# First token group normalised by VectorE, late constants moved behind the fifth group, three query banks

## The diff under test

- Group 0 of layer 0 is normalised by VectorE, as (x - mean) * rstd, tile by tile, between the moments of groups 1 and 2; GpSimd leaves out the shift of that group. Its transposes go into banks 0 and 1, two tiles each, and ScalarE copies each half. The values and queries of the first half are multiplied as soon as it is there.
- The late constants are loaded by the SP queue, behind group 4 of x. Their seven casts are spread over groups 1 to 4, between the copy of the values and the copy of the next transposes.
- Queries and keys use banks 4, 5 and 3 in turn, where they used 4 and 5; the counts of the routing move from bank 3 to bank 1.
- TensorE's dummy matmuls at the start are fewer (2 + 1 + 1 behind the weights' transposes, where there were 3 + 7 + 4).

```diff
--- before.py
+++ after.py
@@ -285,17 +285,20 @@
         nc.gpsimd.tensor_tensor(ve[n][:, :], mv[n][:, :, 1], eps4[:, :], ALU.add).then_inc(ve_ready[layer], 1)
         pool.wait_ge(ve_ready[layer], g + 1)
         nc.gpsimd.tensor_tensor(rstd[n][:, :], ve[n][:, :], mhalf[:, :], ALU.pow).then_inc(rstd_part[layer], 1)
+        if layer == 0 and g == 0:
+            return
+        n_shift = g + layer
         pool.wait_ge(rstd_part[layer], g + 1)
         nc.gpsimd.tensor_tensor(minus[n][:, :], mv[n][:, :, 0], rstd[n][:, :], ALU.mult).then_inc(shift_part[layer], 1)
-        pool.wait_ge(shift_part[layer], g + 1)
+        pool.wait_ge(shift_part[layer], n_shift)
         nc.gpsimd.tensor_tensor(shift[n][:, :], zero4[:, :], minus[n][:, :], ALU.subtract).then_inc(rstd_ready[layer], 1)
 
     def normalise(act, layer, g, lo=0, hi=GT):
         n = g % NB
-        act.wait_ge(rstd_ready[layer], g + 1)
+        act.wait_ge(rstd_ready[layer], g + layer)
         if g >= NB:
             if layer == 0:
-                act.wait_ge(xT_ps, g - NB + 1)
+                act.wait_ge(xT_ps, g - NB + 2)
                 act.wait_ge(xn_saved[n], g // NB * 16)
             else:
                 act.wait_ge(xT2_ps, g - NB + 1)
@@ -306,15 +309,28 @@
             last.then_inc(xn_ready[layer], 1)
 
 
+    def normalise_first(v):
+        v.wait_ge(rstd_part[0], 1)
+        for k in range(GT):
+            nc.vector.tensor_scalar(xn[0][:, k, :], x_sb[:, k, :], mv[0][:, k, 0:1], rstd[0][:, k:k + 1],
+                                    ALU.subtract, ALU.mult).then_inc(xn_ready[0], 1)
+
     def keep_warm(n, bank=2):
         for _ in range(n):
             nc.tensor.matmul(ps[bank], zeros_bf[:, :], zeros_bf[:, :].unsqueeze(1).broadcast_to([P, 4, P]),
                              start=True, stop=True)
 
+    def xT_first(pe):
+        for h in range(2):
+            for t in range(2):
+                pe.wait_ge(xn_ready[0], 2 * h + t + 1)
+                last = nc.tensor.transpose(ps[h][:, t * P:(t + 1) * P], xn[0][:, 2 * h + t, :], ident)
+            last.then_inc(xT_ps, 1)
+            keep_warm(1)
+
     def xT_tensor(pe, g, p):
-        pe.wait_ge(xn_ready[0], g + 1)
-        if from_(g, 2):
-            pe.wait_ge(xT_ready, g - 1)
+        pe.wait_ge(xn_ready[0], g + GT)
+        pe.wait_ge(xT_ready, max(g, 2))
         for k in range(GT):
             last = nc.tensor.transpose(ps[p][:, k * P:(k + 1) * P], xn[g % NB][:, k, :], ident)
         last.then_inc(xT_ps, 1)
@@ -325,26 +341,38 @@
 
     def values1_tensor(pe, g, p):
 
-        pe.wait_ge(xT_ready, g + 1)
         for h in range(2):
-            if g:
-                pe.wait_ge(v_raw, g * 2 + h - 1)
-            for t in range(2):
-                last = nc.tensor.matmul(ps[6 + h][:, t * NV:(t + 1) * NV], xT[p][:, 2 * h + t, :], w_in[:, 2 * D:NQ],
-                                        start=True, stop=True)
-            last.then_inc(v_ps, 1)
+            values1_half(pe, g, h, p)
+
+    def values1_half(pe, g, h, p):
+        pe.wait_ge(xT_ready, g + 2 if g else h + 1)
+        if g:
+            pe.wait_ge(v_raw, g * 2 + h - 1)
+        for t in range(2):
+            last = nc.tensor.matmul(ps[6 + h][:, t * NV:(t + 1) * NV], xT[p][:, 2 * h + t, :], w_in[:, 2 * D:NQ],
+                                    start=True, stop=True)
+        last.then_inc(v_ps, 1)
+
+    def qk_bank(g, h):
+        return ps[(4, 5, 3)[(2 * g + h) % 3]]
 
     def queries1_tensor(pe, g, h, p):
 
-        if g:
-            pe.wait_ge(rope_ready, g * 2 + h - 1)
+        if g * 2 + h >= 3:
+            pe.wait_ge(rope_ready, g * 2 + h - 2)
         for t in range(2):
-            last = nc.tensor.matmul(ps[4 + h][:, t * 2 * D:(t + 1) * 2 * D], xT[p][:, 2 * h + t, :], w_in[:, 0:2 * D],
+            last = nc.tensor.matmul(qk_bank(g, h)[:, t * 2 * D:(t + 1) * 2 * D], xT[p][:, 2 * h + t, :], w_in[:, 0:2 * D],
                                     start=True, stop=True)
         last.then_inc(qk_ps, 1)
 
+    def xT_first_scalar(act):
+        for h in range(2):
+            act.wait_ge(xT_ps, h + 1)
+            nc.scalar.copy(xT[0][:, 2 * h:2 * h + 2, :].rearrange("p a b -> p (a b)"), ps[h][:, 0:2 * P]
+                           ).then_inc(xT_ready, 1)
+
     def xT_scalar(act, g, p):
-        act.wait_ge(xT_ps, g + 1)
+        act.wait_ge(xT_ps, g + 2)
         if from_(g, 2):
             act.wait_ge(qk_ps, (g - 1) * 2)
         nc.scalar.copy(xT[p][:, :, :].rearrange("p a b -> p (a b)"), ps[p]).then_inc(xT_ready, 1)
@@ -360,7 +388,7 @@
     def rope_products(v, g, h):
 
         v.wait_ge(qk_ps, g * 2 + h + 1)
-        raw = ps[4 + h].rearrange("p (t h d) -> p t h d", t=2, d=DH)
+        raw = qk_bank(g, h).rearrange("p (t h d) -> p t h d", t=2, d=DH)
         for name, a in (("cos", qkv3), ("sin", qk_exp)):
             last = nc.vector.tensor_tensor(a[:, ds(g * GT + 2 * h, 2), 0:2 * D].rearrange("p t (h d) -> p t h d", d=DH),
                                            raw, by_position(name), ALU.mult)
@@ -418,7 +446,7 @@
 
 
 
-    counts = ps[3][:, 0:NPRE]
+    counts = ps[1][:, 0:NPRE]
     tile_ranks = ps[0][:, 0:NT * NE].rearrange("p (a e) -> p a e", e=NE)
 
     def rank_tensor(pe):
@@ -1233,7 +1261,10 @@
             load_x(0)
             load_x(1)
             sp.wait_ge(wts_in, 16 * 4)
-            for g in range(2, NG):
+            for g in range(2, 5):
+                load_x(g)
+            sp.dma_start(cq[:, 0:NCONST - NKEPT], consts[:, NKEPT:]).then_inc(passing_in, 16)
+            for g in range(5, NG):
                 load_x(g)
             for n, w in enumerate((Wo, W_r, W_k, W_v)):
                 sp.dma_start(w_raw[:, 3 + n, :], w).then_inc(w_late_in, 16)
@@ -1246,7 +1277,7 @@
 
             def save(g):
                 n = g % NB
-                sp.wait_ge(xn_ready[0], g + 1)
+                sp.wait_ge(xn_ready[0], g + GT)
                 sp.dma_start(xn_dram.rearrange("(n p) d -> p n d", p=P)[:, g * GT:(g + 1) * GT, :], xn[n][:, :, :]
                              ).then_inc(xn_saved[n], 16)
             def load_w2(e):
@@ -1313,31 +1344,32 @@
             for n, w in enumerate((Wq, Wk, Wv)):
                 act.dma_start(w_raw[:, n, :], w).then_inc(wts_in, 16)
             act.dma_start(w_in[:, 3 * D:NQ], Wg).then_inc(wts_in, 16)
-            act.dma_start(cq[:, 0:NCONST - NKEPT], consts[:, NKEPT:]).then_inc(passing_in, 16)
             act.wait_ge(wT_ps, 1)
             nc.scalar.copy(w_in[:, 0:2 * D], ps[4][:, 0:2 * P])
             nc.scalar.copy(w_in[:, 2 * D:3 * D].rearrange("p (e h) -> p h e", h=H),
                            ps[4][:, 2 * P:3 * P].rearrange("p (h e) -> p h e", e=DH)).then_inc(wT_ready, 1)
-            normalise(act, 0, 0)
-            xT_scalar(act, 0, 0)
+            xT_first_scalar(act)
             normalise(act, 0, 1)
             for g in range(NG):
                 for h in range(2):
                     values1_scalar(act, g, h)
+                if g == 1:
+                    act.wait_ge(passing_in, 16)
+                    nc.scalar.copy(ones_bf[:, :], passing("ones"))
+                    nc.scalar.copy(tri_bf[:, :], passing("tri_excl"))
+                if g == 2:
+                    nc.scalar.copy(tri_r[:, :], passing("tri_incl"))
+                    nc.scalar.copy(ones_r[:, :], passing("ones"))
+                if g == 3:
+                    nc.scalar.copy(token[:, :, :].rearrange("p g n -> p (g n)"), passing("token"))
+                    nc.scalar.copy(row_mat[:, :], const("row_no").broadcast_to([P, P]))
+                if g == 4:
+                    nc.scalar.copy(row_no2[:, :, :], passing("iota").unsqueeze(2).broadcast_to([P, P, 2])
+                                   ).then_inc(small_ready, 1)
                 if g + 1 < NG:
                     xT_scalar(act, g + 1, 1 - g % 2)
                 if g + 2 < NG:
                     normalise(act, 0, g + 2)
-                if g == 0:
-                    act.wait_ge(passing_in, 16)
-                    nc.scalar.copy(ones_bf[:, :], passing("ones"))
-                    nc.scalar.copy(tri_bf[:, :], passing("tri_excl"))
-                    nc.scalar.copy(tri_r[:, :], passing("tri_incl"))
-                    nc.scalar.copy(ones_r[:, :], passing("ones"))
-                    nc.scalar.copy(token[:, :, :].rearrange("p g n -> p (g n)"), passing("token"))
-                    nc.scalar.copy(row_mat[:, :], const("row_no").broadcast_to([P, P]))
-                    nc.scalar.copy(row_no2[:, :, :], passing("iota").unsqueeze(2).broadcast_to([P, P, 2])
-                                   ).then_inc(small_ready, 1)
             exp_relu(act, 0)
             act.wait_ge(w_late_ps, 1)
             nc.scalar.copy(wT[:, 0:3, :].rearrange("p a b -> p (a b)"), ps[0][:, 0:3 * P])
@@ -1452,19 +1484,22 @@
             for n in range(3):
                 last = nc.tensor.transpose(ps[4][:, n * P:(n + 1) * P], w_raw[:, n, :], ident)
             last.then_inc(wT_ps, 1)
-            keep_warm(3)
```

(23 more changed lines are left out.)

## The computation

```python
xn = _layernorm(x, axis=-1)
x = x + L0_attn(xn, Wq, Wk, Wv, Wo) + L0_ffn(xn, Wg, bg, W1, b1, W2, b2)
xn = _layernorm(x, axis=-1)
x = x + L1_attn(xn, w_qkv, w_proj, b_proj) + L1_ffn(xn, W_r, W_k, W_v, mu_r, mu_k)

# L0_attn: causal linear attention, 16 heads of 8
q, k = _rope(x @ Wq.T, x @ Wk.T)
q, k = elu(q) + 1, elu(k) + 1
# L0_ffn: 8 experts, the best 2 of each token
gate_probs = softmax(x @ Wg + bg)
_, top_idx = top_k(gate_probs, 2)
```

## Baseline

| | us |
|---|---|
| median of 3 runs (lowest, highest) | 356.3 (356.16, 356.3) |
| the profiled execution: its time, its span | 356.63, 354.8 |
| busy in the span: TensorE, VectorE, ScalarE, GpSimd | 340.7, 318.8, 272.5, 210.4 |
| from 11 to 37 us (26.0): TensorE, VectorE, ScalarE, GpSimd busy | 25.34, 23.55, 22.15, 24.32 |
| mean granted TensorE clock (1.00 is 2.4 GHz) | 0.995 |

### One profiled run, no edit

How to read it: one execution, slowest core, us unless ns; L and a number is a source line. 1 busy time by engine, 2 the same in 40 slices (tenths; PEclk the granted TensorE clock), 3 DMA queues, 4 the chain that set the end, 5 groups by cost and what they waited for, 6 DMA issues and landing times.

```text
span 354.8 us, 9147 instructions
## 1 busy us (share of the span) xinstructions
PE 340.7 (96%) x2498; PEld 297.2 (84%) x2498; DVE 318.8 (90%) x629; ACT 272.5 (77%) x767; POOL 210.4 (59%) x231
## 2 busy tenths in 40 slices
PE   8999968999999999999999999999999899999995
PEld 3788524699999999999999899999998687778885
DVE  3998899799999999999899899998987799998665
ACT  3887957966988888888687878778985987777751
POOL 3899201853343666766676768777877268884110
PEclk9999989999999999999999999999999999999999
DMA  6866295345353545554555644565452002221112
GB/s 190 237 187 188 82 427 188 107 143 140 98 164 113 173 140 161 148 165 128 178 153 147 172 148 145 158 174 150 132 136 76 17 7 54 60 62 30 30 31 59
DMA packets 45520, 46.98 MB, mean 132 GB/s; under 512 B 6928, under 2 KB 33712, under 8 KB 45216
## 3 DMA queue, kind: packets, MB, share of 16 engines
q1 hardware_dynamic: 40288, 36.88, 33.8%
q0 software_dynamic: 4320, 8.86, 9.5%
q10 hardware_dynamic: 864, 0.67, 0.7%
HBM read 32.88 MB, written 13.50 MB: 131 GB/s over the span
## 4 chain that ended last, share of the span: by engine, by line
PE 86%; DVE 7%; ACT 2%; DMA 2%; issue 2%; POOL 0%; DVEq 0%; POOLq 0%
PE banks L546 18%; PE banks L533 18%; PE banks L672 7%; PE banks L673 7%; PE banks L984 3%; PE banks L342 3%; PE banks L311 3%; PE banks L517 3%; PE banks L1013 2%; PE banks L1060 2%; PE banks L1042 2%; PE banks L333 2%; PE banks L1022 2%; PE banks L748 2%; PE banks L994 2%
## 5 line engine op out<-in xcount | busy, mean ns | idle before, releaser
L461 POOL DMA_INDIRECT xg<-xn_rows,slot_tok x71 | 77.9, 1098 | 77.6 <-PE banks L517 41.6
L563 ACT ACTIVATE xT<-banks,b1T 128x128 f32<-128x128 f32 x284 | 81.7, 375 | 18.1 <-PE banks L533 17.8
L478 POOL DMA_INDIRECT qk_exp<-expert_rows,ranki x64 | 74.1, 1158 | 19.1 <-issue 18.8
L546 PE MATMUL banks<-w_sb,xT 128*128 x568 | 79.0, 282 | 0.0
L533 PE MATMUL banks<-xgT,w 128*128 128x128 f32 x568 | 75.4, 276 | 0.1
L546 PEld LDWEIGHTS banks<-w_sb,xT 128*128 128x128 f32 x568 | 69.3, 192 | 0.6
L533 PEld LDWEIGHTS banks<-xgT,w 128*128 128x128 f32 x568 | 69.0, 192 | 0.6 <-issue 0.6
L684 DVE TENSOR_TENSOR cq<-banks,phi 128x360 f32<-128x360 f32 (+1 forms) x96 | 47.3, 548 | 7.1 <-PE banks L673 6.4
L656 DVE TENSOR_TENSOR low<-outer,high 128x1152 fp32r<-128x1152 f32 x32 | 43.5, 1358 | 4.5 <-ACT high L650 4.3
L650 ACT CAST high<-outer 128x1152 fp32r<-128x1152 f32 x32 | 36.9, 1154 | 9.9 <-DVE outer L639 8.6
L693 DVE TENSOR_REDUCE sums<-cq 128x144 f32<-128x1152 f32 x32 | 43.0, 1342 | 0.1
(11 more groups left out here) (206 smaller groups left out, 687.8 us busy)
## 6 DMA issues: line engine op xcount, KB each, us to landing
w<-in_L_ffn_W SPq DMA_DIRECT2D x71, 256.0 KB
expert_rows<-ye SPq DMA_DIRECT2D x71, 64.0 KB
expert_rows<-x_sb SPq DMA_DIRECT2D x2, 2048.0 KB, 9.0
x_sb<-in_L_attn_x SPq DMA_DIRECT2D x8, 256.0 KB, 4.0
xn_rows<-xn SPq DMA_DIRECT2D x8, 256.0 KB, 2.4
w_sb<-in_L_ffn_W SPq DMA_DIRECT2D x8, 256.0 KB, 3.2
out<-outer SPq DMA_DIRECT2D x7, 256.0 KB, 2.4
xg<-xn_rows,slot_tok POOLq DMA_INDIRECT x71
```

Of the source, the lines that this page charges most:

```text
L461: pool.indirect_dma_start(out=xg[n][:, :], out_offset=None, in_=xn_dram, in_offset=bass.IndirectOffsetOnAxis(ap=slot_tok[:, j:j + 1], axis ...
L478: pool.indirect_dma_start(out=y_moe[:, i, k, :], out_offset=None, in_=y_dram, in_offset=bass.IndirectOffsetOnAxis(ap=ranki[:, 0, k, i:i + ...
L546: last = nc.tensor.matmul(y, hidT[p][:, c, :], w2_sb[:, ds(e * NC + c, 1), :], start=False, stop=(c == NC - 1))
L563: last = nc.scalar.activation(hidT[p][:, c, :], slot_bank(j)[:, c * P:(c + 1) * P], ACT.Gelu_apprx_tanh, bias=b1T[:, ds(e * NC + c, 1)])
```

## On the chip

About level: a run takes 0.34% less time than it did.

The changed kernel takes 355.0 us (median of 16 executions, 354.26 to 357.15), the kernel before 356.31 (median of 16, 355.65 to 357.66). The ratio is 0.9966 with a 95% interval of 0.9954 to 0.9978: by the ratio 1.2 us faster, 0.8 to 1.6 (the medians differ by 1.3). The profiled execution of the changed kernel took 354.26 us, with a span of 352.5 and a mean granted clock of 1.000. That is its fastest execution, and 2.3 less in span than the profiled one of before (354.8, at 0.995); so the two traces overstate the gain, and part of this document is on why.

A forecast was written before the change was run, and what follows sets the result against it. The prediction took a chain of waits through token groups and routing into the experts, on TensorE and VectorE, as the bound. Gains of 1.9 and 0.8 made 2.7, of which it kept 1.6: 354.7 us, range 353.7 to 355.8.

The forecast's parts named there:

- An earlier first group: Layer 0, groups 0 and 1: VectorE normalises group 0, so values of group 1 start near 12.3 instead of 14.22, 1.9 gained.
- The casts fit ScalarE's idle time: Layer 0, groups 1 to 2: casts of 0.2 to 0.3 fit ScalarE's idle 0.5 before each xT copy, 0.8 more gained.
- VectorE takes 1.1 back within the groups: Layer 0 token groups: rope products and moments keep VectorE busy until about 34.4 instead of 35.6, leaving 1.6 of 2.7.
- The third bank does not shorten VectorE's part and only lets TensorE run ahead: Layer 0 queries and keys: the third bank leaves VectorE's busy stretch until about 34.4 unshortened; no gain of its own given.
- The rest carries through almost whole: After the token groups, routing into the experts on TensorE and VectorE: an earlier start reaches the end almost undiminished.
- The way to a slower kernel: TensorE gaps near 7.5, 10.3 and 12 us halve its clock over one group: 3.2 lost, 357.9 us; slower given 0.04.

## Looking back

### Why the time came out near the forecast, and which steps did not hold

The forecast was 354.7 us with a range of 353.7 to 355.8; the kernel takes 355.0, by the ratio 1.2 us less than before (0.8 to 1.6). With an idle gap of TensorE in the routing filled by dummy matmuls, which holds its mean clock at 0.998 to 1.000 in both kernels, the gain is 1.28 (355.71 against 354.43). The main cause is that the token stage ends earlier: the choice of experts begins 2.78 us earlier (32.99 instead of 35.77). About 1.0 of that is lost again in the choice itself, where VectorE waits for GpSimd, and 1.79 are left at the scan of the counts, the operation of VectorE that follows the choice. The direction and the size of the net were right. The split was not, and that the net came out near is in part luck: of the 1.1 that the forecast took off within the groups only 0.3 was lost, and a loss of 1.0 that it did not have stood in the choice.

- **An earlier first group.** The forecast had the values' matmuls of group 0 near 8.8 and of group 1 near 12.3; they began at 8.63 and 11.96. VectorE normalised the four tiles in 1.11, where the forecast had under 1.0, and x arrived 0.36 earlier (statistics began at 4.30 instead of 4.66), so ScalarE normalised group 1 from 8.90 instead of 9.3. That earlier arrival is not shown to be the change's: with the constants ahead of x again it was there too (4.28), and the kernel before in two variants had 4.44 and 4.94. This step held, with some 0.36 of the 2.78 owed to the arrival.
- **The casts fit ScalarE's idle time.** The interval from group 1 to group 2 fell from 4.00 to 3.17, as forecast. With the casts put back after group 0 the values of group 2 began 0.97 later and the choice 0.67 later. But the scan was then only 0.15 later, so this part of the change carried little to the end.
- **VectorE takes 1.1 back within the groups: this step failed.** The forecast counted 2.6 for four rope products, little less than four rows of 0.68, and 1.25 for moments; from start to start four products take 2.4 and moments 1.2, and they began at 12.09 and not at 12.5. VectorE was through with the groups at 32.8 and not at 34.4. Between group 2 and the choice only 0.3 was lost (3.09 gained at the values of group 2, 2.78 at the choice).
- **The third bank does not shorten VectorE's part and only lets TensorE run ahead: this step failed too.** With two banks the choice began at 34.40 instead of 32.99. A group with moments takes VectorE 3.56 us and TensorE 3.17, so with two banks TensorE fell behind in the groups with moments, and in each of the last two groups that VectorE had ahead of the choice it then waited 0.58 for TensorE. Running ahead is what saves the time: with three banks VectorE then works through its backlog at 2.4 a group. At the scan 0.56 of the 1.41 was left, and at equal clock the kernel with two banks took 0.6 longer.
- **The rest carries through almost whole: this missed the loss that did occur.** GpSimd was busy for 24.32 of the 26 us from 11 to 37 before, and its rotary sums ended at 35.70 instead of 36.04. VectorE, 2.78 earlier, now starts choosing while they run, and its operations with two inputs in SBUF took 1.58 and 0.93 where they had taken 0.55 and 0.42. With the sum of one group left out they took 0.47 and 0.42, and the way from choice to scan fell from 7.69 to 6.70, which is what it had been before the change. At an equal mean clock of TensorE that kernel took 1.0 less than the changed one (353.98 against 354.99, at 0.993 to 0.995) or 0.7 less (355.49 against 356.21, at 0.988 to 0.990), by three executions of it each; so most of the loss reaches the end. Leaving the same sum out of the kernel before gave nothing measurable (ratio 0.9990, 0.9974 to 1.0005). VectorE itself loses 1.5 in the choice; 0.5 of it is hidden, as the scan had waited for TensorE's counts anyway, which stand behind dummy matmuls.

The Trainium skill has this loss in "SBUF — State Buffer", section "Who interferes with whom": a VectorE instruction with two SBUF inputs contends with a GpSimd instruction that reads SBUF, the port pair they share is an exclusive lock, so that the later one waits, and a reduction does not contend. The trace agrees: a sum of GpSimd takes 1.28, the second of the two long operations ended at 35.98, 0.28 behind the end of the last sum, the reductions kept their 0.42, and the rope products, which read PSUM and one SBUF tensor, kept their 0.68 beside GpSimd's sums.

- **TensorE's clock in the token groups.** The way to a slower kernel, half clock in the gaps that open on TensorE, did not happen: the granted clock was 1.00 up to 52 us in the changed kernel. The clock matters elsewhere. In the routing TensorE is idle for 3.4 us, before and after the change, and in some executions the dummy matmuls behind that gap run at 1.2 GHz: six of them took 2.77 instead of 1.46. The profiled execution of before had this and that of the changed kernel had not, which adds to the difference of the two spans: 1.79 at the scan, 2.3 at the end, where the medians differ by 1.3. With the gap filled by 15 more dummy matmuls the changed kernel took 354.28 to 354.63 in all six executions, at a clock of 1.000.

Where the mean clock is 0.989, the low clock behind that gap lasts twice as long: the one profiled execution of this kind (the kernel with the casts put back) worked at 1.2 GHz for about 6 us where before had about 3. Left open are three things. The exact worth of the casts is below what the timings resolve. Why the clock falls behind that gap in one execution and not in the next is not shown, nor why filling the gap gave the kernel before 0.7 more than its own executions at full clock had. And the first group's share was not measured by putting it back: the traces give 2.26 at the values of group 1, and at the scan, where 1.79 are left in all, taking away the third bank costs 0.56 and the spread casts 0.15. What is left over, about 1.1, would be the first group's with the earlier arrival of x (an estimate, if the parts add up).

### What to carry to other kernels

When a stage is made earlier for one engine, look at which engine does not move with it, and what the two do side by side afterwards: here GpSimd was 94% busy, stayed nearly where it was, and took 1.0 of 2.8 us from VectorE by contention that the profile of before showed only as 0.12 us on one operation (0.55 instead of 0.43). Price a run of operations on one engine from start to start and not by the length of a row, since neighbouring rows overlap. Where executions spread by 1 us or more, compare them at equal granted clock, or fill the idle gap that drops it, before reading a gain of 0.3% out of two traces.

### What the runs showed of the hardware

- VectorE's 128x256 operation on two SBUF tensors took 0.42 to 0.47 us with none of GpSimd's 128x512 sums beside it, and 0.51 to 1.58 when it began while one ran. In six such cases with GpSimd's last sum it ended 0.28 to 0.29 after that sum had ended, though it had begun between 0.2 and 0.9 before that end (0.51 and 0.55 us in two forms of the kernel before, 0.92, 0.93, 0.93 and 1.22 in forms of the changed one). GpSimd is slowed as well: one of its sums took 1.46 instead of 1.28, three of them 3.92 instead of 3.75, and a subtraction of 128x9 that began beside such an operation 0.39 where it takes 0.20 otherwise.
- The same idle gap of 3.4 us on TensorE was followed by 1.2 GHz in one execution and by 2.4 GHz in another of nearly the same program. With 15 more dummy matmuls in it (0.22 us each) all six executions stayed at 2.4 GHz.
